# One four-slot cast stream for all weights in an attention and mixture-of-experts layer

### What is the reference?

```python
x = x + attn(layernorm(x))     # linear attention, elu+1 feature map, 16 heads
x = x + ffn(layernorm(x))

# ffn: a = tokens, E = 8 experts, D = 1024, F = 2048, top 2 of 8
routed_in = x[None] * sigmoid(masked_scores).T[:, :, None]
mid = einsum('ead,edf->eaf', routed_in, w_in_e)
sw = einsum('ead,edf->eaf', routed_in, w_sw_e)
h = silu(mid) * sw
out = einsum('eaf,efd->ead', h, w_out_e)
# shared expert, on the ungated x
shared = (silu(x @ w_in_s.T) * (x @ w_sw_s.T)) @ w_out_s.T
return shared + sum(out, axis=0)
```

### What does the change do?

`landO`, the one slot of w_out, becomes a fourth slot of `landA`. One stream of four slots serves all weights, in the same order of loads, and casts alternate between VectorE and ScalarE. As w_out of the first expert is now in the same stream, the stage before the experts drains six chunks per token tile in place of four, so it casts all 48 chunks of the first expert; the later experts' w_out is cast where it was.

```diff
-        landA = E_(nc.sbuf_tensor("landA", [128, 3072], F32))
-        landO = E_(nc.sbuf_tensor("landO", [128, 1024], F32))
+        landA = E_(nc.sbuf_tensor("landA", [128, 4096], F32))
...
-        p.mksem(ctx, "sLXa", "sLXb", "sW0", "sW1", "sW2",
-                "sC0", "sC1", "sC2", "sO0", "sO1",
-                "sD0", "sD1", "sLC", "sSELP", "sGF", "sST",
+        p.mksem(ctx, "sLXa", "sLXb", "sW0", "sW1", "sW2", "sW3",
+                "sC0", "sC1", "sC2", "sC3", "sLC", "sSELP", "sGF", "sST",
                 "sPE", "sVE", "sAC", "sPO")
...
-        wcs = CastStream(p, [landA[:, 1024 * s:1024 * (s + 1)] for s in range(3)],
-                         ["sW0", "sW1", "sW2"], ["sC0", "sC1", "sC2"],
-                         ["vector", "scalar", "vector"])
-        ocs = CastStream(p, [landO[:, 0:1024]],
-                         ["sO0"], ["sD0"], ["scalar"])
+        wcs = CastStream(p, [landA[:, 1024 * s:1024 * (s + 1)] for s in range(4)],
+                         ["sW0", "sW1", "sW2", "sW3"], ["sC0", "sC1", "sC2", "sC3"],
+                         ["vector", "scalar"])
+        ocs = wcs
...
-                mk = wcs.drain(4, dst_free=dfree)
+                mk = wcs.drain(6, dst_free=dfree)
...
-            wod_cur = []
+            wod_cur = mark_hc1
```

### Where does the old version spend its time?

One profiled execution on the slowest core, in us unless ns is written; L12 is line 12 of the kernel. 1 busy time (PEld: TensorE's weight loads), 2 busy tenths in 40 slices (PEclk: granted clock), 3 DMA queues, 4 the chain that ended last, 5 costly groups with the idle time before them and its releaser, 6 DMA issues.

```text
span 5111.6 us, 41223 instructions; the slowest of 8 cores (5062.2 to 5111.6 us)
## 1 busy us (share of the span) xinstructions
PE 3842.7 (75%) x15778; PEld 1609.4 (31%) x15778; DVE 1213.8 (24%) x1807; ACT 921.0 (18%) x1196; POOL 19.1 (0%) x42
## 2 busy tenths in 40 slices
PE   1565639797877969797885828787978878697978
PEld 0222213343333324243332213232433333242423
DVE  2334312131212212121212331221312122221211
ACT  1000021212212121211210111212122121212110
POOL 0000000000000000000000000000000000000000
PEclk9777669898998989898997759898989889898977
DMA  4010142432415253342504041524324152523410
GB/s 149 25 38 0 46 134 79 138 115 83 144 54 173 66 157 86 112 128 70 156 30 145 0 153 51 174 79 137 108 90 140 58 165 61 170 78 120 124 62 33
DMA packets 139232, 502.10 MB, mean 98 GB/s; under 512 B 17111, under 2 KB 17146, under 8 KB 139038
## 3 DMA queue, kind: packets, MB, share of 16 engines
q1 hardware_dynamic: 136158, 491.01, 31.4%
q0 software_dynamic: 2880, 8.46, 0.5%
HBM read 490.98 MB, written 8.42 MB: 98 GB/s over the span
## 4 chain that ended last, share of the span: by engine, by line
PE 43%; DMA 37%; ACT 9%; DVE 6%; issue 4%; SPq 1%; POOL 0%; ACTq 0%; DVEq 0%; POOLq 0%
DMA landO<-w_out_e 18%; PE PS L710 12%; PE PS L665 11%; PE PS L674 11%; DMA landA<-w_sw_e 7%; DMA landA<-w_in_e 6%; ACT wod L93 5%; DMA landO<-w_out_s 2%; PE PS L294 2%; PE PS L463 1%; PE PS L302 1%; PE PS L486 1%; PE PS L409 1%; ACT wbfA L93 1%; DMA landA<-w_in_s 1%
## 5 line engine op out<-in xcount | busy, mean ns | idle before, releaser
L665 PE MATMUL PS<-scr,wbfA 128*128 128x512 bf16 x4096 | 1143.1, 430 | 568.2 <-DVE qh L687 559.6
L710 PE MATMUL PS<-wod,qh 128*128 128x512 bf16 x4608 | 1043.2, 390 | 53.6 <-DVE qh L687 53.6
L674 PE MATMUL PS<-scr,wbfB 128*128 128x512 bf16 x4096 | 1041.6, 400 | 0.0
L687 DVE TENSOR_TENSOR qh<-m,PS 128x512 bf16<-128x512 f32 x576 | 394.0, 687 | 2241.1 <-ACT m L684 2241.0
L665 PEld LDWEIGHTS PS<-scr,wbfA 128*128 128x128 bf16 x4096 | 422.5, 106 | 1184.9 <-issue 812.6
L710 PEld LDWEIGHTS PS<-wod,qh 128*128 128x128 bf16 x4608 | 458.6, 100 | 633.6 <-issue 145.2
L684 ACT ACTIVATE m<-PS 128x512 f32<-128x512 f32 x576 | 339.2, 594 | 1509.4 <-PE PS L674 1509.1
L674 PEld LDWEIGHTS PS<-scr,wbfB 128*128 128x128 bf16 x4096 | 427.0, 104 | 573.4 <-issue 160.3
L93 ACT CAST wod<-landO 128x1024 bf16<-128x1024 f32 x288 | 300.8, 1045 | 951.6 <-DMA landO<-w_out_e 846.0
L717 DVE SCALAR_TENSOR_TENSOR xh<-PS,xh 128x1024 f32<-128x1024 f32 x144 | 176.0, 1223 | 474.0 <-PE PS L710 474.0
L96 DVE CAST wbfB<-landA 128x1024 bf16<-128x1024 f32 x208 | 143.6, 693 | 351.5 <-DMA landA<-w_sw_e 287.4
(11 more groups left out here) (103 smaller groups left out, 976.7 us busy)
## 6 DMA issues: line engine op xcount, KB each, us to landing
landA<-w_in_e SPq DMA_DIRECT2D x256, 512.0 KB, 5.6
landA<-w_sw_e SPq DMA_DIRECT2D x256, 512.0 KB, 5.5
landO<-w_out_e SPq DMA_DIRECT2D x256, 512.0 KB, 3.4
landA<-w_in_s SPq DMA_DIRECT2D x32, 512.0 KB, 5.5
landA<-w_sw_s SPq DMA_DIRECT2D x32, 512.0 KB, 5.5
landO<-w_out_s SPq DMA_DIRECT2D x32, 512.0 KB, 3.3
landA<-wqT SPq DMA_DIRECT2D x16, 512.0 KB, 5.2
landA<-woT SPq DMA_DIRECT2D x16, 512.0 KB, 5.3
```

Of the source, the lines that this page charges most:

```text
L665: p.op("tensor", lambda E, f=f, d=d, mb=mb, r=rhs_ap: E.matmul(out=bank(mb), lhsT=wbfA[:, 2048 * d + 128 * f:2048 * d + 128 * f + 128], rh ...
L674: vmm = p.op("tensor", lambda E, f=f, d=d, sb_=sb_, r=rhs_ap: E.matmul(out=bank(sb_), lhsT=wbfB[:, 2048 * d + 128 * f:2048 * d + 128 * f + ...
L687: last_h[f] = p.op("vector", lambda E, f=f, sb_=sb_: E.tensor_tensor(out=qh[:, 512 * f:512 * (f + 1)], in0=m2s[f % 2], in1=bank(sb_), op=A ...
L710: vom = p.op("tensor", lambda E, f=f, j=j, h2=h2, g0=g0: E.matmul(out=bank(g0 + h2), lhsT=qh[:, 512 * f + 128 * j:512 * f + 128 * (j + 1)] ...
```

### What were the times without the change?

| | |
|---|---|
| time, median of 3 runs | 5116.46 us (5116.36 to 5120.71) |
| time of the profiled execution | 5113.42 us |
| its span, slowest core | 5111.6 us (cores: 5062.2 to 5111.6) |
| TensorE busy | 3842.7 us (75%) |
| VectorE busy | 1213.8 us (24%) |
| ScalarE busy | 921.0 us (18%) |
| chain that ended last | PE 43%, DMA 37%, ACT 9%, DVE 6%, issue 4% |
| DMA | 502.10 MB, mean 98 GB/s |

### What was predicted before the run?

The prediction took the weight stream to bound each expert's period; 736 us saved over 16 periods plus 24 us at the first experts made 760 us, hence 4355 us, range 4265 to 4490.

### What happened to the run time?

New time over old: 0.822, so faster.

The changed kernel takes 4212.9 us (median of 10 runs) against 5116.41 us for the kernel before (10 runs); the ratio is 0.822, 95% interval 0.8195 to 0.8245.

A forecast was written before the change was run, and what follows sets the result against it.

The forecast's parts named there:

- That TensorE waited behind w_out's casts: Steps f of a period: ScalarE's silu and with it TensorE wait behind each w_out cast, 78 us for 28 of matmuls.
- That a period is 84 us without transfers and then the stream of loads: One expert's period, 225.1 us before: about 84 us when no new weight can be cast, the other 141 us transfers.
- 44 chunks at 2.0 us each: Weight loads of a period not prefetched, at the pace that a higher DMA share with the fourth slot might give.
- the 172 us that the prediction had for 2.0 us a chunk: Period at 2.0 us per chunk, about where matmuls, two units of 83 us and their bubbles, take over.
- The predicted 179 us: Period taken for the changed kernel: 46 us saved in each of 16 periods.
- 185 us at the old rate of loads: Period if chunks keep the old 2.30 us: 84 us plus 101 us for 44 chunks, 40 us less than before.
- the saving per period, 46 us: Expert periods: each shortened by 46 us, to 179 us; 736 us over 16 periods.
- the first expert of each half, 12 us each: First expert of each half: w_out moves into the stage before, its own 74 us fall; 12 us saved each, 24 in all.
- 16 more chunks at 2.1 us, 34 us: Stage ahead of each half's first expert: 82 us plus 16 x 2.1 for the w_out moved there.
- where 46 was forecast: First expert of each half: its 74 us fall to about 28 once its w_out is cast in the stage before.
- the predicted 736 + 24 = 760 us: Whole kernel: 736 us saved over 16 periods plus 24 us at the two first experts, giving about 4355 us.
- The fourth slot: Shared weight ring: DMA share of 0.80 can rise; period 185 us at the old pace, 172 at 2.0 us per chunk, 179 taken.

### Why the time fell further than predicted

**The main cause: loads of w_out had one slot, so that only one was in flight.** Each was load, cast, load in series, 4.52 us for 512 KB. With the change the 16 loads of w_out in one expert's period are issued within 27 us in place of 74, which is 46 of the 51.5 us that a period lost; those of w_in and w_sw, now with four slots too, take 7 us less, and the rest of the period grew by 2. Giving w_out two slots of its own, with nothing else changed but the place of eight small tensors, took the kernel to 0.898 of its time; sharing four slots took it to 0.822. Casting on two engines with one slot gave only 0.993, and four slots with w_out cast on ScalarE alone gave 0.820. So the depth did it, and the alternate caster for w_out didn't matter. Not tried alone were a ring of four for w_out of its own and the new order of casts for w_in and w_sw (VectorE and ScalarE by turns, before VectorE, ScalarE, VectorE).

**That TensorE waited behind w_out's casts: right.** A wait behind a cast was in truth a wait for its data. TensorE's idle time ahead of the first matmuls of a step of w_in and w_sw fell from 568.2 to 21.8 us, though ScalarE still casts half of w_out ahead of silu.

**That a period is 84 us without transfers and then the stream of loads: right in kind, but too short by 7 us, and no longer the limit after the change.** The load issues of SyncE show it. The stream is counted here from the first load of a period that waits for its slot to be free to the last load of w_out, and the rest is what the period has beside it, both in the mean of 16 periods:

| slots | period, us | stream, us | rest, us |
|---|---|---|---|
| three, and one for w_out (before) | 227.6 | 136.6 | 91.0 |
| the same, w_out cast on two engines | 223.6 | 132.6 | 91.0 |
| three, and two for w_out | 196.5 | 106.4 | 90.1 |
| three, shared | 189.9 | 98.4 | 91.5 |
| four, shared (the change) | 176.1 | 82.8 | 93.3 |

As long as the stream is the limit, the rest is 90 to 91.5 us whatever the slots. The 84 us had been read from a window that counted the landing and the cast of the last chunk with the stream, and 44 chunks at 2.0 us each left them out. The other error goes the other way: 44 chunks took 82.8 us, 1.9 each. By the stream alone the period would now be 91 + 83 = 174 us; the 172 us that the prediction had for 2.0 us a chunk came near to it by luck, as its two errors nearly cancel. It is 176 us, and that is two units of 512 tokens with 83 us of matmuls each and about 10 us of gaps. Leaving out the later experts' w_out loads, 134 MB, lowered the period by no more than 3 us, to about 174, which shows that the matmuls bind it; the stream comes close behind. The predicted 179 us was a compromise between those 172 us and 185 us at the old rate of loads.

**The term that failed first: the saving per period, 46 us, was 51.5.** The period before was taken from one pair of rows, 225.1 us, where the mean of sixteen is 227.6; and 179 was to be 176. Over 16 periods that is 5.5 x 16 = 88 us.

**The term that failed second: the first expert of each half, 12 us each, was 31 and 25.** The first expert's w_out moved into the stage ahead of the experts, and the prediction gave that stage 16 more chunks at 2.1 us, 34 us, but left the 32 chunks already there at their old pace. The ring deepened for these too: from its first transpose to the first expert's first matmul the stage grew by 17 us in the first half (95.4 to 112.1) and 18 us in the second (87.0 to 104.9). The first expert's 16 steps then took 40 us less, where 46 was forecast. That makes 23 and 22 us; the other 8 and 2 us lie ahead of that stage, and their cause stays open. And the prediction credited the early casts of the first w_out with the gain. They are a loss: with four slots kept and these casts put back into the first expert's own steps, the way from that stage's start to the first product was about 30 us shorter in each half, and the kernel took 4118 us, 0.813 of the kernel before. In that stage TensorE is 11% busy, so nothing hides the 16 loads, while in the first eight of an expert's 16 steps matmuls do.

**The sum.** The spans differ by 904.6 us: 16 x 51.5 = 824, 56 at the first experts, and 25 at the end of the profiled execution of the kernel before, whose core 1 ended with a granted clock of 0.81 (its last expert took 138 us from the first product on, where the first half's took 113). Whether the other executions of that kernel end so is not known. Against the predicted 736 + 24 = 760 us that is 88 + 32 + 25 = 145 us more. The mechanism was right; both sized terms were too small.

**The fourth slot was worth more than the prediction gave it.** It put the period at 185 us for the old pace of three slots and at 179 us with the fourth, 6 us. With three slots in the shared ring the period was 190 us, with four 176: 14 us. In the mean the stream of a period took 98.4 us with three slots and 82.8 with four, of which some 2 us are the one chunk more that the fourth slot lets be issued ahead. DMA share goes with it: 0.79 with three slots, 0.89 to 0.95 with four.

**What the load itself costs.** For the experts' weights, with one in flight 512 KB land in 3.4 us (median), with two in 4.2, with three in 4.8 to 5.6, with four in 5.7 to 6.3 in the changed kernel. Four loads thus land in less than twice the time of one. An estimate of the DMA engines' own work per chunk is the same at either depth: 0.38 of the 4.52 us pitch with one slot and 0.95 of the 1.8 us between issues with four are both 1.7 us. By it about half of a lone load's 3.4 us is time in which they move nothing, and another load can fill it. The Trainium skill ("DMA: Bandwidth & Descriptors", Anatomy of one DMA) fits one DMA of GpSimd's path as about 2.0 us plus bytes at 436 GB/s, which gives an estimate of 3.2 us for 512 KB. The loads here are issued by SyncE, for which that fit is not given; alone they took 3.3 to 3.4 us, close to it.

### What carries over to other kernels?

Look for a stream whose loads and casts alternate on one slot: its pitch is landing plus cast plus handover, and a second caster helps little (0.993); more loads in flight do, until another engine becomes the limit, here TensorE at a DMA share of 0.95. Two slots were not enough here (0.898), three in a shared ring were better (4463 of 5063 us), four reached the matmuls' own time. And move loads towards stages where matmuls run, not into a stage that already waits for loads: that part of the change cost about 30 us in each half. And when a period is added up from a window and a count of chunks, both have to end at the same event: here 84 us, read from a window, should have been 91 beside the count.

### What did the runs show of the hardware that was not expected?

- Loads of 512 KB kept the 16 DMA engines 0.95 busy and moved 302 GB/s over 28 us with four slots on core 1 while all eight cores ran the same program; the same loads with one slot moved 126 GB/s at a share of 0.38.
- The granted clock of TensorE was 0.78 in the stage where steps were 9 us apart with 3.45 us of work in them, and 1.00 in the same stage once the steps followed each other; one 128x512 matmul took 430 ns on the mean of its line before and 380 ns after.
